# A two-layer hybrid megakernel: the state-space phase unrolled and its side work spread over other engines and DMA

## The chip, the cores and the metric

One Trainium2 core runs one program. The metric is the device time of one execution in microseconds, lower is better. The core has five engines with an instruction queue each: TensorE (PE; its weight loads are shown as PEld), VectorE (DVE), ScalarE (ACT), GpSimd (POOL) and SyncE (SP, which here only issues DMAs). Each engine works through its own list in order and waits on semaphores that other engines or DMAs raise.

## The reference

The input `x` is 4 x 1024 tokens of 128 channels, float32. Eight blocks follow, each `x = x + block(layernorm(x))`: a linear attention, a mixture of 32 narrow experts, a linear recurrence, the same mixture, a selective state-space block, a mixture of 8 experts of width 128, an mLSTM, and the 8 experts again. The state-space block is the one that this change rewrites:

```
xn   = x * rsqrt(mean(x*x) + eps) * norm_scale          # on the layernormed x
hidden, gate = split(xn @ in_w + in_b)                  # 256 channels each
conv = silu(causal depthwise convolution of hidden, 4 taps)
ts, Bm, Cm = split(conv @ xproj_w)                      # 64, 16 and 16 columns
delta = softplus(ts @ dt_w + dt_b)
for t in time:                                          # per channel i and state n, 16 states
    state = exp(-exp(A_log) * delta_t) * state + delta_t * B_t[n] * conv_t
    y_t   = sum over n of state * C_t[n]  + D * conv_t
out  = (y * silu(gate)) @ out_w + out_b
```

In the 8-expert block each token goes to its two best experts and to one shared expert; an expert is `silu(x @ w1) * (x @ w3)`, then `@ w2`.

## The kernel before

All activations stay in SBUF in the tile `X`. The phases run strictly one after another: at the end of a phase every engine raises `phase_done`, and all wait for all four. Within a phase each engine has a hand-written list, interleaved from small pieces.

**The state-space phase** (`ssm_order` and `ssm_vector`, `ssm_pool`, `ssm_scalar`, `ssm_tensor`, lines 1417 to 1795). Channels lie on the 128 partitions in two blocks, time on the free axis. A batch row (1024 steps) is cut in two halves of 512 steps, so there are eight halves, and in each one 16 states times 2 blocks are done: 256 units. I call the two units of one state a step; there are 128 steps. A unit is: ACT writes `exp(negA * delta)` to a PSUM bank (L1695, two banks in rotation); POOL multiplies `du` with the broadcast row of B into `ssm_dbu` (L1613, four buffers); DVE runs the scan over time (L1541) and multiplies by the broadcast row of C, which lies in PSUM (L1552); PE adds the products over the states with an identity matmul (L1780). The rows of B and C come to 128 partitions by a selection matmul on PE (L1766 for B, L1771 for C); B is then copied to SBUF by ACT (L1686), C is read from PSUM. In even halves DVE copies the last column of each unit's state (L1548) so that the next half continues from it.

Between the steps stand the pieces that prepare the next half, at steps that two tables fix (`HALF0`, `HALF1`: piece, and the step on POOL, DVE, PE and ACT): layernorm statistics and normalisation, the projections, the convolution as four matmuls with diagonal weights, silu, the split of the B and C rows into three bfloat16 parts (DVE, L1505 to L1508), softplus (ACT, L1680) with its last additions and `du = delta * conv` on DVE (L1521 to L1529). After a half, DVE forms `y + D * conv` and times the gate (L1560, L1563); after a row PE multiplies by `out_w` (L1790) and DVE adds to `X` (L1571). The first and the last row are written out, the two in the middle are one loop with register-valued waits. At the start of the phase the selection matrix, the diagonal weights and `-exp(A_log)` are built (L1574 to L1580, L1618), and all wait for them.

**The 8-expert phases** (`mlp_*` with `kind == 1`, nine slots of expert work for each of eight groups of 512 tokens). Per slot PE does three groups of three matmuls (lines 859 to 861), DVE three products (L705, L719, L731), ACT a copy, a silu and the rounding of `h` to `hh` (L799, L808, L792), POOL the remainder `hl` (L842). `h`, `hh` and `hl` have two buffers, freed when PE has used them. DVE adds a finished group to `X` (L739) at slot 12 or 3.

**The mLSTM phase** (`ml_*`): eight chunks of 128 steps, four batch rows each. At the start of a chunk DVE copies the chunk of the transposed input to `ml_xc` (L1944) and one of the row sums to `ml_ac` (L1943); PE makes q and k from `ml_xc` (L2206) into one bank, then v and k (L2224).

Of the kernel before, what the change touches and what calls it, by code (L numbers as in the profile page):

```python
# [40 lines left out]
def build(nc, A, out, order=ORDER):  # L41
    ctx = ExitStack()
    with ctx:
# [48 lines left out]
        ssm_D = sb("ssm_D", [P, 2])  # L92
        ml_qk_w = sb("ml_qk_w", [P, 2, MH * MQK])
# [22 lines left out]
        for blk in range(2):  # L116
# [13 lines left out]
        f0s_lo = sb("f0s_lo", [P, 3, P], FP32R, region)  # L130
        st1 = sb("st1", [P, 3, SLOTS1, P], where=region)
# [7 lines left out]
            ("xT", [P, W], FP32), ("qkv", [P, 3, SUP, 3 * C], FP32), ("braw", [65, 4 * C], FP32), ("bp", [65, 3, 4 * C], BF16), ("bias", [65, 4 * C], BF16), ("ones", [65, P], BF16), ("sq", [P, SUP, 2 * C], FP32),  # L139
# [5 lines left out]
        for n, shape, dt in (("xT", [P, W], FP32), ("xh", [P, 2, W], FP32R), ("xl", [P, 2, W], FP32R),  # L145
# [5 lines left out]
                             ("t1", [P, 2, W], FP32), ("h", [P, 2, W], FP32), ("hh", [P, 2, W], FP32R),  # L151
                             ("hl", [P, 2, W], FP32R), ("yT", [P, W], FP32)):
# [11 lines left out]
            ("gs", [P, 2, 2, W], FP32), ("cv", [P, 2, 2, W], FP32), ("ts", [SSM_R, W], FP32), ("v0", [96, W], FP32),  # L164
            ("r", [96, W], FP32), ("bc", [96, 2, W], BF16), ("zb", [P, 2, W], FP32), ("ez", [P, 2, W], FP32), ("uz", [P, 2, W], FP32), ("lz", [P, 2, W], FP32),
            ("delta", [P, 2, 2, W], FP32), ("du", [P, 2, 2, W], FP32), ("negA", [P, 2, SSM_N], FP32),
            ("last", [P, 2 * SSM_N], FP32), ("bs", [P, 2, W], FP32), ("dbu", [P, 4, W], FP32),
            ("st", [P, 4, W], FP32), ("sc", [P, 4, W], FP32), ("y2", [P, 2, W], FP32), ("yb", [P, 2, NT], FP32),
            ("sel1", [96, 32], FP32), ("sel", [96, 32, P], BF16), ("diag", [P, 2, SSM_K, P], FP32))}
# [80 lines left out]
        (s_const, s_diag, s_rms, s_rpow, s_prod, s_evac, s_silu, s_split, s_soft, s_delta, s_du, s_bb, s_bc, s_bs, s_da, s_dbu, s_scan,  # L250
         s_mult, s_acc, s_y, s_y3, s_out, s_oadd, s_pb) = (sem("s_" + n) for n in (
             "const",
             "diag",
             "rms", "rpow",
             "prod", "evac",
             "silu",
             "split",
             "soft",
             "delta", "du",
             "bb", "bc",  # L260
             "bs",
# [110 lines left out]
        def lo_pool(e, k):  # L372
            e.wait_ge(hi_split, k + 1)
            if k < 3:
                nc.gpsimd.tensor_tensor(f0_lo[:, k, :, :], st0[:, k, :, :], f0_hi[:, k, :, :].bitcast(FP32), ALU.subtract)
                kk = I0 if k == 2 else P
                nn = P if k == 2 else I0
                nc.gpsimd.tensor_tensor(f0s_lo[0:kk, k, 0:nn], st0s[0:kk, k, 0:nn], f0s_hi[0:kk, k, 0:nn].bitcast(FP32),
                                        ALU.subtract)
            else:  # L380
                nc.gpsimd.tensor_tensor(f1_lo[:, k - 3, :, :], st1[:, k - 3, :, :], f1_hi[:, k - 3, :, :].bitcast(FP32),
                                        ALU.subtract)
# [141 lines left out]
        class Mlp:  # L524

            def __init__(self, kind, calls):
# [4 lines left out]
                self.steps = 9 if kind == 0 else 12  # L531
                self.slot0 = sum(NSUP * (SLOTS0 if c == 0 else SLOTS1) for c in calls)
# [26 lines left out]
        def mlp_order(m, lane, fori, prep, parts, back, late, finish):  # L559

            L = m.slots
            stages = m.stages[lane]

# [22 lines left out]
            def body(it, is_first, last):  # L586
                for q in range(2 * L):
# [10 lines left out]
                    if q == m.finish_odd_at and not is_first:  # L598
                        finish(it * 2 - 1, 1)
                    if q == m.finish_at:  # L600
# [21 lines left out]
        def mlp_vector(e, m, ln0):  # L622
# [85 lines left out]
            def gated(par, j, q, mm, rr):  # L708
                b, K, routed = (par * m.slots + q) % 2, m.width(q), q < m.routed
                e.wait_ge(m_silu, mm + (CREDIT + 1))  # L710
                e.wait_ge(m_up, mm + 1)
                if not routed:
                    e.wait_ge(m_hl, mm + (CREDIT - 1))
                dst = (D["t1"] if routed else D["h"])[0:K, b, :]
# [7 lines left out]
            def weighted(par, j, q, mm, rr):  # L722
# [3 lines left out]
                if q < m.routed:  # L726
                    if m.kind == 0:
                        e.wait_ge(m_bc, rr + 1)
                    e.wait_ge(m_hl, mm + (CREDIT - 1))
                    by = WB[b][:, :] if m.kind == 0 else D["wb"][:, slot % 3, :]  # L730
                    nc.vector.tensor_tensor(D["h"][:, b, :], D["t1"][:, b, :], by, ALU.mult).then_inc(m_h, 1)  # L731
# [18 lines left out]
        def mlp_scalar(e, m, ln0):  # L750
# [37 lines left out]
            def round_h(par, j, q, mm, rr):  # L788
                b, K = (par * m.slots + q) % 2, m.width(q)
                e.wait_ge(m_h, mm + (CREDIT + 1))  # L790
                e.wait_ge(m_down, mm + (CREDIT - 1))
# [31 lines left out]
        def mlp_pool(e, m, ln0):  # L823
# [14 lines left out]
            def front(par, j, q, mm, rr):  # L838
                b, K = (par * m.slots + q) % 2, m.width(q)
                e.wait_ge(m_hh, mm + 1)  # L840
                e.wait_ge(m_down, mm + (CREDIT - 1))
# [5 lines left out]
        def mlp_tensor(e, m, ln0):  # L847
# [75 lines left out]
            def back(par, j, q, mm):  # L923
                b, K = (par * m.slots + q) % 2, m.width(q)
# [69 lines left out]
        def lin_vector(e, ln0):  # L994
            D = lin
            V = nc.vector
            V.memset(D["ones"][:, :], 1.0)
# [4 lines left out]
            for k, ins in enumerate((  # L1002
                    lambda: V.tensor_copy(D["bp"][:, 0, :], D["braw"][:, :]),
                    lambda: V.tensor_tensor(D["braw"][:, :], D["braw"][:, :], D["bp"][:, 0, :], ALU.subtract),
                    lambda: V.tensor_copy(D["bp"][:, 1, :], D["braw"][:, :]),
                    lambda: V.tensor_tensor(D["bp"][:, 2, :], D["braw"][:, :], D["bp"][:, 1, :], ALU.subtract))):
                ins().then_inc(l_bias, 1)
                e.wait_ge(l_bias, k + 2)
            for k in range(3):
                last = V.tensor_copy(D["bias"][32 * k:32 * k + 1, :], D["bp"][32 * k:32 * k + 1, k, :])  # L1010
# [275 lines left out]
        def rnn_vector(e, ln0):  # L1286
            D = rnn

            def stage(s, i, b, par):
                if s == 0:  # L1290
                    ln_vector_stats(e, i + ln0, i)
                elif s == 1:
                    ln_vector_norm(e, i + ln0, i)
            spectral_vector(e, stage)

# [24 lines left out]
        def rnn_pool(e, ln0):  # L1320
            def todo(tau, tile):
# [4 lines left out]
                if 5 <= tau <= 7:  # L1326
                    lo_pool(e, tau - 2)
            unrolled(3, todo)
# [18 lines left out]
        def rnn_tensor(e, ln0):  # L1347
# [50 lines left out]
            for i in range(NSUP):  # L1398
# [3 lines left out]
                for k in range(SUP):  # L1402
# [17 lines left out]
        HALF1 = [("bias", 0, 0, 0), ("h0", 0, 0, 1), ("h1", 0, 0, 1), ("g0", 0, 3, 4), ("g1", 0, 3, 4), ("c0", 0, 5, 6), ("c1", 0, 6, 7),  # L1420
                 ("silu", 0, 0, 8), ("ts", 0, 9, 10), ("bc", 0, 10, 11), ("split", 12, 0, 0), ("dt0", 0, 11, 12),
                 ("dt1", 0, 12, 13), ("soft", 0, 0, 13), ("delta", 14, 0, 0)]
        HALF0 = [("stats0", -6, 0, 0), ("rms0", -5, 0, 0), ("norm0", -4, -3, -2), ("stats1", -3, 0, 0), ("rms1", -2, 0, 0),
# [3 lines left out]
        RESULT_AT = 2  # L1427
        PRODUCTS = {"norm0": -2, "norm1": -1, "h0": 0, "h1": 1, "g0": 2, "g1": 3, "c0": 4, "c1": 5, "ts": 6, "bc": 7,
                    "dt0": 8, "dt1": 9}

        def ssm_order(fori, lane, prep, far, front, back, finish, result):

            def prepare(half, b, at, what):
                prep(what, b, half, at + PRODUCTS.get(what, 0))

            for piece in HALF0:
                prepare(0, 0, 2, piece[0])  # L1440
            far(0, 0, 0)
            far(0, 0, 1)
            front(0, 0, 0)

            def body(b, is_first, last):
                for q in range(2 * SSM_N):
# [935 lines left out]
```

## Time and profile before

| what | value |
|---|---|
| median of 3 runs | 2683.12 us (2675.41 to 2697.95) |
| the profiled execution's own time | 2677.16 us |
| its span, first to last instruction | 2675.4 us |
| PE busy | 2164.8 us, 81% |
| DVE busy | 1733.3 us, 65% |
| ACT busy | 1370.7 us, 51% |
| POOL busy | 1113.0 us, 42% |
| mean granted TensorE clock | 0.876 of 2.4 GHz |
| DMA | 12.50 MB, nearly all in the first 50 us |

A busy share over the whole span mixes eight phases with different limits, so it says little; the phases have to be read one by one. The span is cut there by the first and last instructions of each phase: state-space 964 to 1700 us, the 8 experts 1700 to 1995 and 2385 to 2675, mLSTM 1995 to 2385.

### The profile page before, as it was taken

How to read it: one execution, taken by the hardware profiler on the slowest of the kernel's cores; microseconds unless marked ns; L12 is line 12 of the kernel's file. 1: busy time of each engine (PE TensorE's matmuls, PEld its weight loads, DVE VectorE, ACT ScalarE, POOL GpSimd, SP SyncE). 2: the span in 40 equal slices, each digit the busy share in tenths (PEclk: the TensorE clock that was granted, in tenths of full speed). 3: DMA queues.
4: the chain of work that ended last, by engine and by line, in shares of the span. 5: the costliest groups of instructions: out<-in, count | busy, mean ns of one | idle time of the engine just before them, and what ended most of it. 6: DMA issues, size and time to landing. Idle time of an engine off the chain costs nothing. (4 is left out here: it accounts for less than half of the span.)

```text
span 2675.4 us, 31789 instructions
## 1 busy us (share of the span) xinstructions
PE 2164.8 (81%) x8749; PEld 1312.8 (49%) x8749; DVE 1733.3 (65%) x3968; ACT 1370.7 (51%) x2360; POOL 1113.0 (42%) x914
## 2 busy tenths in 40 slices
PE   7699999779999966677766785688864899868887
PEld 5566677546666732233332242355542455545554
DVE  6566666626666637978979879576665245537665
ACT  5366666415666636555545655366643223316665
POOL 3155555404555534544534545244430122224444
PEclk9699999779999988889878898799986668969999
DMA  5000000000000000000000000000000000000000
GB/s 133 1 1 1 1 0 1 1 0 1 1 1 0 1 0 0 1 0 0 1 1 0 0 0 1 0 1 1 0 0 0 1 1 0 0 0 5 9 8 12
DMA packets 12980, 12.50 MB, mean 5 GB/s; under 512 B 3216, under 2 KB 10670, under 8 KB 12846
## 3 DMA queue, kind: packets, MB, share of 16 engines
q1 hardware_dynamic: 12846, 10.97, 1.5%
q8 instruction: 52, 0.85, 0.1%
q14 instruction: 82, 0.67, 0.1%
HBM read 8.87 MB, written 2.10 MB: 4 GB/s over the span
## 5 line engine op out<-in xcount | busy, mean ns | idle before, releaser
L842 POOL TENSOR_TENSOR mlp_hl<-mlp_h,mlp_hh 128x512 fp32r<-128x512 f32 (+1 forms) x416 | 538.3, 1294 | 633.8 <-ACT mlp_hh L792 633.0
L1613 POOL TENSOR_TENSOR ssm_dbu<-ssm_du,ssm_bs 128x512 f32<-128x512 f32 x256 | 321.1, 1276 | 313.1 <-ACT ssm_bs L1686 209.2
L792 ACT ACTIVATE mlp_hh<-mlp_h 128x512 fp32r<-128x512 f32 (+1 forms) x416 | 262.3, 630 | 353.5 <-PE bank L861 292.7
L859 PE MATMUL bank<-mlp_xh,f_hi 128*128 128x512 f32 x800 | 353.7, 442 | 79.3 <-DVE mlp_t L719 38.5
L716 DVE SCALAR_TENSOR_TENSOR mlp_t<-bank,bu_sb,mlp_sil 128x512 f32<-128x512 f32 x256 | 191.9, 750 | 212.2 <-ACT mlp_sil L805 197.5
L861 PE MATMUL bank<-mlp_xh,f_lo 128*128 128x512 f32 x800 | 321.4, 402 | 0.0
L860 PE MATMUL bank<-mlp_xl,f_hi 128*128 128x512 f32 x800 | 321.3, 402 | 0.0
L1695 ACT ACTIVATE bank<-ssm_delta,ssm_negA 128x512 f32<-128x512 f32 x256 | 173.5, 692 | 212.3 <-DVE ssm_st L1541 212.1
L1780 PE MATMUL bank<-ssm_sc,ident 128*128 128x512 f32 x512 | 277.3, 669 | 0.8 <-DVE ssm_sc L1552 0.8
L859 PEld LDWEIGHTS bank<-mlp_xh,f_hi 128*128 128x128 f32 x800 | 154.9, 194 | 182.2 <-ACT mlp_sil L808 53.0
L859 PE MATMUL bank<-mlp_hh,f_hi 128*128 128x512 f32 x400 | 206.5, 516 | 7.9 <-POOL mlp_hl L842 7.7
L805 ACT ACTIVATE mlp_sil<-bank,bg_sb 128x512 f32<-128x512 f32 (+1 forms) x272 | 185.9, 684 | 35.4 <-PE bank L861 34.0
L731 DVE TENSOR_TENSOR mlp_h<-mlp_t,bank 128x512 f32<-128x512 f32 x256 | 176.1, 688 | 30.4 <-DVE mlp_t L716 21.3
L1771 PE MATMUL bank<-ssm_bc,ssm_sel 96*128 96x512 bf16 x128 | 55.1, 430 | 172.1 <-DVE ssm_sc L1552 172.1
L459 POOL TENSOR_TENSOR ln_rstd<-ln_var,minus_half 128x4 f32<-128x4 f32 x64 | 65.5, 1023 | 289.2 <-DVE ln_var L455 279.4
L1552 DVE TENSOR_TENSOR ssm_sc<-ssm_st,bank 128x512 f32<-128x512 f32 x256 | 166.1, 674 | 12.4 <-PE bank L1771 12.4
L861 PEld LDWEIGHTS bank<-mlp_xh,f_lo 128*128 128x128 f32 x800 | 154.4, 193 | 36.4
L860 PEld LDWEIGHTS bank<-mlp_xl,f_hi 128*128 128x128 f32 x800 | 156.0, 195 | 23.3
L1780 PEld LDWEIGHTS bank<-ssm_sc,ident 128*128 128x128 f32 x512 | 107.4, 215 | 118.0 <-issue 107.2
L1541 DVE TENSOR_TENSOR_SCAN ssm_st<-bank,ssm_last,ssm_dbu 128x512 f32<-128x512 f32 x128 | 157.2, 1267 | 11.9 <-ACT bank L1695 8.3
L1541 DVE TENSOR_TENSOR_SCAN ssm_st<-bank,ssm_dbu 128x512 f32<-128x512 f32 x128 | 150.4, 1210 | 22.2 <-ACT bank L1695 12.9
L860 PE MATMUL bank<-mlp_hl,f_hi 128*128 128x512 f32 x400 | 160.6, 402 | 0.0
(424 smaller groups left out, 4154.5 us busy)
## 6 DMA issues: line engine op xcount, KB each, us to landing
X<-in_L_attn_a_x SPq DMA_DIRECT2D x4, 512.0 KB, 5.5
out<-X SPq DMA_DIRECT2D x8, 256.0 KB, 2.0
st<-in_L_ffn_w SPq DMA_DIRECT2D x3, 512.0 KB, 5.2
ssm_in_w<-in_L_attn_a_in_w SPq DMA_DIRECT2D x1, 256.0 KB
lin_qkv_w<-in_L_attn_a_qkv_w SPq DMA_DIRECT2D x1, 192.0 KB, 3.8
ssm_out_w<-in_L_attn_a_out_w SPq DMA_DIRECT2D x1, 128.0 KB
lin_braw<-in_L_attn_a_qkv_b SPq DMA_DIRECT2D x1, 97.5 KB
ssm_xbc<-in_L_attn_a_xproj_w SPq DMA_DIRECT2D x3, 32.0 KB
```

Source lines behind the costliest of these rows:

```text
L716: ins = nc.vector.scalar_tensor_tensor(dst, UB[b][0:K, :], bu_sb[0:K, q:q + 1], D["sil"][0:K, b, :], ALU.add, ALU.mult)
L731: nc.vector.tensor_tensor(D["h"][:, b, :], D["t1"][:, b, :], by, ALU.mult).then_inc(m_h, 1)
L792: nc.scalar.activation(D["hh"][0:K, b, :], D["h"][0:K, b, :], ACT.Copy).then_inc(m_hh, 1)
L805: ins = nc.scalar.activation(D["sil"][0:K, b, :], GB[b][0:K, :], ACT.Silu, bias=bg_sb[0:K, q:q + 1])
L842: nc.gpsimd.tensor_tensor(D["hl"][0:K, b, :], D["h"][0:K, b, :], D["hh"][0:K, b, :].bitcast(FP32), ALU.subtract).then_inc(m_hl, 1)
L859: nc.tensor.matmul(dst, weights(k, q, 0), hi, start=start, stop=False)
L860: nc.tensor.matmul(dst, weights(k, q, 0), lo, start=False, stop=False)
L861: return nc.tensor.matmul(dst, weights(k, q, 1), hi, start=False, stop=stop)
L1541: nc.vector.tensor_tensor_scan(D["st"][:, ring, :], DABANK[blk][:, :], D["dbu"][:, ring, :], last if half else 0.0, ALU.mult, ALU.add).the ...
L1613: nc.gpsimd.tensor_tensor(D["dbu"][:, (2 * n + blk) % RING, :], D["du"][:, half, blk, :], D["bs"][:, n % 2, :], ALU.mult).then_inc(s_dbu, 1)
L1695: nc.scalar.activation(DABANK[blk][:, :], D["delta"][:, half, blk, :], ACT.Exp, scale=D["negA"][:, blk, n:n + 1]).then_inc(s_da, 1)
L1780: nc.tensor.matmul(YBANK[blk][:, :], ident[:, :], D["sc"][:, (2 * n + blk) % RING, :], start=(n == 0), stop=(n == SSM_N - 1)).then_inc(s_a ...
```

## The change

- The eight halves of the state-space phase are written out; there is no loop. One table (`SSM_AT`) fixes the step of each piece, the same for all halves.
- B rows: ACT's copy of the 32 B and C rows in float32 (`ssm_v`) is stored to DRAM by SP, and SP loads two rows at a time, broadcast to 128 partitions (512 KB), into one of two buffers, each when POOL has used the one before last. PE's B matmul and ACT's copy are gone.
- Three PSUM banks for the decays instead of two, six `ssm_dbu` buffers instead of four; POOL works two steps ahead instead of one.
- Off DVE: the B and C split goes to ACT (casts) and POOL (subtractions), softplus's last additions and `du` to POOL, in two blocks each; the normalised rows to ACT, the gating product to POOL. Softplus's max and abs are read by ACT straight from PSUM.
- On DVE, a step waits until both its scans have completed; then one copy takes the last columns of both blocks (128x2), then come the two products. The result's addition to `X` is at step 13, PE's at 10.
- The selection matrix (DVE) and the diagonal weights (POOL) are built in the recurrence phase; the selection matrix has only C's 16 columns.
- 8 experts: three buffers for `h`, `hh`, `hl`; DVE's additions to `X` one slot later.
- mLSTM: PE reads q's and k's input in place from `ml_xT`; the two copies are on POOL, and the wait for them stands before the weights of a chunk.
- In the first phase the split bias uses another tile's space.

```diff
-        YBANK, BBANK, CBANK, DABANK, PROD = banks[0:2], banks[2], banks[3], banks[4:6], banks[6:8]
-        UNITS, RING, DA_RING = 2 * SSM_N, 4, 2
+        YBANK, CBANK, DABANK, PROD = banks[0:2], banks[2], banks[3:6], banks[6:8]
+        UNITS, RING, DBU_RING, HALVES_S = 2 * SSM_N, 4, 6, 2 * NB
+        GROUP, GROUPS = 2, SSM_N // 2
```

The table: each piece and its step within a half, by engine.

```diff
+            "tensor": [("h", -1), ("c0", 1), ("c1", 2), ("g", 3), ("ts", 6), ("bc", 7), ("dt", 8), ("result", 10), ("norm", 13)],
+            "scalar": [("h", 0), ("c0", 2), ("c1", 3), ("g", 5), ("silu", 6), ("ts", 7), ("xn0", 7), ("bc", 8), ("dt", 9),
+                       ("exp", 10), ("ln", 11), ("mid", 11), ("xn1", 12), ("norm", 14)],
+            "vector": [("stats0", 2), ("rms0", 3), ("scale0", 5), ("stats1", 6), ("rms1", 7), ("scale1", 9), ("w", 11), ("result", 13)],
+            "gpsimd": [("y0", 1), ("y1", 2), ("pow0", 3), ("rpow0", 4), ("bias", 5), ("pow1", 7), ("rpow1", 8), ("rest", 9),
+                       ("low", 12), ("sum", 12), ("delta", 13), ("du", 14)]}
```

SyncE's list in the phase.

```diff
+        def ssm_sync(e):
+            for c in range(HALVES_S):
+                e.wait_ge(s_evac, product(c, "bc") + 1)
+                e.dma_start(ssm_rows[c % 2], ssm["v0"][0:SSM_N, :]).then_inc(s_sent, 16)
+                e.wait_ge(s_sent, 16 * (c + 1))
+                for g in range(GROUPS):
+                    G = c * GROUPS + g
+                    if G > 1:
+                        e.wait_ge(s_dbu, 2 * GROUP * (G - 1))
+                    e.dma_start(ssm["bs"][:, G % 2, :, :],
+                                ssm_rows[c % 2, g * GROUP:(g + 1) * GROUP, :].rearrange("(a n) t -> a n t", a=1).to_broadcast([P, GROUP, W])
+                                ).then_inc(s_bs[G % 2], 16)
```

A step on VectorE (`ssm_vector`).

```diff
+            def back(c, n):
                 for blk in range(2):
+                    u = c * UNITS + 2 * n + blk
+                    e.wait_ge(s_da, u + 1)
+                    e.wait_ge(s_dbu, u + 1)
+                    V.tensor_tensor_scan(D["st"][:, u % RING, :], DABANK[u % 3][:, :], D["dbu"][:, u % DBU_RING, :],
+                                         D["last"][:, 2 * n + blk:2 * n + blk + 1] if c % 2 else 0.0,
+                                         ALU.mult, ALU.add).then_inc(s_scan, 1)
+                if n == 0 and c:
+                    finish(c - 1)
+                u = c * UNITS + 2 * n
+                e.wait_ge(s_scan, u + 2)
+                if c % 2 == 0:
+                    V.tensor_copy(D["last"][:, 2 * n:2 * n + 2], D["st"][:, u % RING:u % RING + 2, W - 1])
+                e.wait_ge(s_bc, c * SSM_N + n + 1)
                 for blk in range(2):
+                    u = c * UNITS + 2 * n + blk
+                    if u >= RING:
+                        e.wait_ge(s_acc, u + 1 - RING)
+                    V.tensor_tensor(D["sc"][:, u % RING, :], D["st"][:, u % RING, :], CBANK[:, :], ALU.mult).then_inc(s_mult, 1)
```

The pieces that end the preparation of a half, on GpSimd (`ssm_pool`) and on ScalarE (`ssm_scalar`).

```diff
+                elif what == "low":
+                    e.wait_ge(s_mid, c + 1)
...
+                    G.tensor_tensor(D["bc"][64:96, c % 2, :], D["r"][64:96, :], D["bc"][64:96, c % 2, :], ALU.subtract).then_inc(s_low, 1)
+                elif what == "sum":
+                    e.wait_ge(s_ln, c + 1)
+                    for blk in range(2):
+                        G.tensor_tensor(D["lz"][:, blk, :], D["zr"][:, blk, :], D["lz"][:, blk, :], ALU.add).then_inc(s_sum, 1)
+                elif what == "delta":
...
+                        G.tensor_tensor(D["delta"][:, c % 2, blk, :], D["lz"][:, blk, :], D["ez"][:, blk, :],
+                                        ALU.subtract).then_inc(s_delta, 1)
...
+                elif what == "ln":
+                    e.wait_ge(s_exp, c + 1)
+                    S.activation(D["lz"][:, :, :], D["uz"][:, :, :], ACT.Ln).then_inc(s_ln, 1)
+                elif what == "mid":
+                    e.wait_ge(s_rest, c + 1)
+                    for j in (1, 2):
+                        last = S.activation(D["bc"][32 * j:32 * (j + 1), c % 2, :], D["r"][32 * j:32 * (j + 1), :], ACT.Copy)
+                    last.then_inc(s_mid, 1)
```

The 8 experts: the wait of ScalarE's rounding and of GpSimd's remainder, with `ring` 3 there and 2 in the 32 experts.

```diff
-                e.wait_ge(m_down, mm + (CREDIT - 1))
+                e.wait_ge(m_down, mm + (CREDIT + 1 - m.ring))
```

The mLSTM: q and k on TensorE (`ml_tensor`, `pre`).

```diff
-                e.wait_ge(g_xc, c + 1)
-                nc.tensor.matmul(TB[:, :], D["qk_pad"][:, k % 2, k // 2, :], D["xc"][:, par, :], start=True,
+                nc.tensor.matmul(TB[:, :].rearrange("p (b t) -> p b t", b=NB), D["qk_pad"][:, k % 2, k // 2, :],
+                                 D["xT"][:, :].rearrange("p (b t) -> p b t", b=NB)[:, :, bass.ds(c * P, P)], start=True,
```

## Rows read from the trace of the kernel before

**Rows 1.** Busy time per stretch: stretch, length, PE, PEld, DVE, ACT, POOL (instructions), clock, DMA

```profile
964.00:1700.00 736.00, 516.39 (x1216) 221.07 (x1216) 593.57 (x894) 388.71 (x591) 352.86 (x284) 0.86 0.00 1
...
1700.00:1995.00 295.00, 233.47 (x889) 145.95 (x889) 191.95 (x563) 172.29 (x304) 115.71 (x99) 0.91 0.00 1
1995.00:2385.00 390.00, 307.13 (x1880) 177.47 (x1880) 177.20 (x533) 109.28 (x232) 86.35 (x66) 0.73 0.00 1
```

**Rows 2.** Order of time, VectorE: start, duration, operation, count [idle before]

```profile
1021.55 2.44 DVE L1541 TENSOR_TENSOR_SCAN ssm_st<-bank,ssm_dbu 128x512 f32<-128x512 f32 x2 [1.45 <-POOL ssm_dbu L1613]
...
1122.89 2.45 DVE L1541 TENSOR_TENSOR_SCAN ssm_st<-bank,ssm_last,ssm_dbu 128x512 f32<-128x512 f32 x2
1125.26 1.26 DVE L1552 TENSOR_TENSOR ssm_sc<-ssm_st,bank 128x512 f32<-128x512 f32 x2
1126.44 2.45 DVE L1541 TENSOR_TENSOR_SCAN ssm_st<-bank,ssm_last,ssm_dbu 128x512 f32<-128x512 f32 x2
...
1683.18 2.45 DVE L1541 TENSOR_TENSOR_SCAN ssm_st<-bank,ssm_last,ssm_dbu 128x512 f32<-128x512 f32 x2
```

**Rows 3.** Groups by line, 964 to 1700: count, busy us, mean ns, idle before

```profile
L1613 POOL TENSOR_TENSOR ssm_dbu<-ssm_du,ssm_bs 128x512 f32<-128x512 f32 x256 | 321.1, 1276 | 313.1 <-ACT ssm_bs L1686 209.2 <-DVE ssm_du L1529 75.9 <-DVE ssm_st L1541 27.7
...
L1552 DVE TENSOR_TENSOR ssm_sc<-ssm_st,bank 128x512 f32<-128x512 f32 x256 | 166.1, 674 | 12.4 <-PE bank L1771 12.4
...
L1602 POOL TENSOR_TENSOR X<-X,ssm_out_b 128x1024 f32<-128x1024 f32 (+1 forms) x4 | 9.4, 2342 | 0.0
...
L459 POOL TENSOR_TENSOR ln_rstd<-ln_var,minus_half 128x4 f32<-128x4 f32 x8 | 8.1, 1014 | 32.4 <-DVE ln_var L455 32.4
```

**Rows 4.** Order of time, VectorE: two instructions, the second waiting for the first

```profile
1093.76 1.23 DVE L1524 SCALAR_TENSOR_TENSOR ssm_delta<-ssm_zb,ssm_lz 128x1024 f32<-128x1024 f32 x1 [0.20 <-ACT ssm_lz L1680]
1095.02 1.23 DVE L1527 TENSOR_TENSOR ssm_delta<-ssm_delta,ssm_ez 128x1024 f32<-128x1024 f32 x1
```

**Rows 5.** Order of time, VectorE: start of phase; layernorm statistics; a result's second addition

```profile
970.81 0.18 DVE L1580 TENSOR_SCALAR ssm_negA<-ssm_negA 128x32 f32<-128x32 f32 x1 [4.23 <-POOL ssm_diag L1618]
...
1087.40 0.86 DVE L445 BATCH_NORM_STATS2 ln_stats<-X 128x6 f32<-128x128 f32 x4
...
1207.30 0.69 DVE L1571 TENSOR_TENSOR X<-X,bank 128x512 f32 x1 [3.12 <-PE bank L1790]
```

**Rows 6.** Single lines, VectorE: count, ns min/median/max, first and last start

```profile
L455 DVE TENSOR_SCALAR ln_var<-ln_mv x64: 155/164/1281, 8.3 to 2599.9; 128x4 f32<-128x4 f32 x64
L1548 DVE COPY ssm_last<-ssm_st x128: 124/136/148, 1023.9 to 1622.6; 128x1 f32<-128x1 f32 x128
```

**Rows 7.** Order of time, TensorE: convolution, a plain step

```profile
1051.51 3.60 PE L1736 MATMUL bank<-ssm_hp,ssm_diag 128*128 128x512 f32 x8
...
1059.04 0.38 PE L1771 MATMUL bank<-ssm_bc,ssm_sel 96*128 96x512 bf16 x1
1059.25 1.88 PE L1780 MATMUL bank<-ssm_sc,ident 128*128 128x512 f32 x4
```

**Rows 8.** Busy time per stretch: two of 10 us within the state-space phase

```profile
1170.00:1180.00 10.00, 4.45 (x6) 1.48 (x6) 9.93 (x11) 6.24 (x9) 2.48 (x2) 0.57 0.00 0
1660.00:1670.00 10.00, 6.34 (x18) 2.42 (x17) 10.00 (x12) 5.36 (x9) 6.83 (x6) 1.00 0.00 0
```

**Rows 9.** DMA issues: count, KB each, median us from issue to landing

```profile
X<-in_L_attn_a_x SPq DMA_DIRECT2D x4, 512.0 KB, 5.5
out<-X SPq DMA_DIRECT2D x8, 256.0 KB, 2.0
```

**Rows 10.** Waits, 1700 to 1995: us in total, times, longest

```profile
ACT mlp_hh L792 <- PE bank L861: 61.8, 56, 2.3
...
PE bank L859 <- DVE mlp_t L719: 18.0, 11, 3.1
PE bank L859 <- ACT mlp_sil L808: 17.0, 23, 1.8
```

**Rows 11.** The tile `ml_xc`: who waited for it (us, times)

```profile
PE bank L2206: 17.0, 8
```

More of the change, by code:

```diff
@@ L562, in mlp_order @@
             stages = m.stages[lane]
+            behind = 1 if lane == "vector" and m.kind == 1 else 0
             def at_slot(part, it, slot):
@@ L1473, in started, with product, turned @@
-        def started(b, half):
-            return isinstance(b, int) and b == 0 and half == 0
+        YBANK, CBANK, DABANK, PROD = banks[0:2], banks[2], banks[3:6], banks[6:8]
+        UNITS, RING, DBU_RING, HALVES_S = 2 * SSM_N, 4, 6, 2 * NB
+        GROUP, GROUPS = 2, SSM_N // 2
+        PRODUCTS = ["h0", "h1", "c0", "c1", "g0", "g1", "ts", "bc", "dt0", "dt1"]
+        def product(c, what):
+            return 22 * (c // 2) + 2 + 10 * (c % 2) + PRODUCTS.index(what)
+        def turned(b, u):
+            return 22 * b + u
@@ new lines, in build, with ssm_order, piece @@
+        SSM_FIRST = {
[4 rows of a table added]
+        LN_PIECES = ("stats0", "rms0", "scale0", "stats1", "rms1", "scale1", "pow0", "pow1", "rpow0", "rpow1", "xn0", "xn1", "norm")
+        DONE_PIECES = ("result", "bias")
+        def ssm_order(lane, prep, ahead, front, back):
+            def piece(what, c):
+                if what in LN_PIECES:
+                    if c % 2 == 0 and c // 2 < NB:
+                        prep(what, c // 2)
+                elif what in DONE_PIECES:
+                    if c % 2 == 0 and c > 1:
+                        prep(what, c // 2 - 1)
+                elif what in ("y0", "y1"):
+                    prep(what, c)
+                elif c < HALVES_S:
+                    prep(what, c)
+            for what in SSM_FIRST[lane]:
+                prep(what, 0)
+            if lane == "tensor":
+                prep("h", 1)
+            for n in range(ahead):
+                front(0, n)
+            for c in range(HALVES_S):
+                for q in range(SSM_N):
+                    if lane == "gpsimd":
+                        for what, at in SSM_AT[lane]:
+                            if at == q:
+                                at_turn(piece, what, c)
+                    if c * SSM_N + q + ahead < HALVES_S * SSM_N:
+                        front(*divmod(c * SSM_N + q + ahead, SSM_N))
+                    back(c, q)
+                    if lane != "gpsimd":
+                        for what, at in SSM_AT[lane]:
+                            if at % SSM_N == q:
+                                at_turn(piece, what, c + (at < 0))
@@ new lines, in at_turn @@
+        def at_turn(piece, what, c):
+            if what in LN_PIECES:
+                piece(what, c + 2 if c % 2 == 0 else -1)
+            elif what in DONE_PIECES:
+                piece(what, c if c % 2 == 0 else -1)
+            elif what in ("y0", "y1"):
+                if c:
+                    piece(what, c - 1)
+            else:
+                piece(what, c + 1)
+        def ssm_sync(e):
+            for c in range(HALVES_S):
+                e.wait_ge(s_evac, product(c, "bc") + 1)
[8 more added lines that the diff above has]
+                                ).then_inc(s_bs[G % 2], 16)
@@ L1588, in ssm_pool, with prep @@
+            V.memset(D["hp"][:, 0, :, 0:SSM_K - 1], 0.0).then_inc(s_const, 1)
+            ssm_order("vector", prep, 0, nothing, back)
+            finish(HALVES_S - 1)
+            prep("result", NB - 1)
         def ssm_pool(e, ln0):
             D = ssm
-            def prep(what, b, half, at):
-                i = b * 2 + int(what[-1]) if what[-1] in "01" else None
-                if what[:-1] == "stats":
+            G = nc.gpsimd
+            def prep(what, c):
+                if what[:-1] in ("pow", "rpow"):
+                    i = c * 2 + int(what[-1])
+                if what[:-1] == "pow":
+                    if i:
+                        e.wait_ge(xn_ready, i + ln0)
@@ L2325, in _ @@
             setup_sync(e)
+            ssm_sync(e)
             e.wait_ge(phase_done, 4 * (len(order) - 1))
```

610 lines of the change are left out of this document (276 added, 334 removed), and 7 rows, old and new, of tables (HALF0, SSM_FIRST).

## The prediction

> **What bounds the kernel now.** I first cut the busy times by phase [rows 1]. The state-space phase is the longest, 736 us, and the only one where VectorE is busiest (594 us); TensorE has 516, GpSimd 353. In the 8-expert and mLSTM phases TensorE leads, and the change touches little there, so the state-space phase decides.
>
> The order of time on VectorE shows the floor [rows 2]. Where nothing interferes, two scans start 3.55 us after the last two, and the two products lie between: VectorE has no gap. 128 such steps make 454 us, but from the first scan (1021.55) to the end of the last step (1683.18 + 3.55) lie 665 us. The missing 211 us are VectorE's other work and its waits, and this is what the change attacks. GpSimd's idle time says which coupling is tight: 209 of 313 us were spent on ScalarE's copy of the B row [rows 3].
>
> **The change, part by part.** I build the new loop from VectorE's list, which stays the longest, and then add what makes it wait.
>
> *The step.* Both scans must now have completed before anything follows. Before, a product started 2.37 us after its pair of scans, 0.08 before the pair's end at 2.45 [rows 2]; where VectorE waits for its own instruction, the next one starts 0.03 after the end (1093.76 + 1.23, then 1095.02) [rows 4]. So each step loses 0.11 us. In even halves one copy replaces two; each put about 0.06 between neighbours, so 0.06 comes back. Steps of 3.66 (64 of them) and 3.60 (64) make 464.6 us, 11 more than now.
>
> *VectorE's side work that stays in the loop.* One softplus operation over 1024 columns, 1.23 us [rows 4], 7 times: 8.6. The two `y + D * conv`, priced as the product of equal size, 0.67 [rows 3], 1.4 together, 7 times: 9.8. Layernorm statistics: 0.86 [rows 5] and about ten tiny operations at 0.164 (the median of one such [rows 6]), 2.5, 6 times: 15. Two additions to X at 0.69 [rows 5], 3 times: 4.1. Sum 37.5, so VectorE alone needs 502 us.
>
> *Waits on TensorE.* A plain step costs it 0.22 for the C row and 1.88 for the sums [rows 7]; the B row's matmul goes. VectorE needs the next C row 3.66 + 2.45 = 6.1 us after the previous products. The first convolution fits: 0.22 + 1.88 + 3.60, next C row at 5.9. The second comes on top: 1.88 + 3.60 + 0.22 later it is 11.6, needed at 9.8: 1.8 us, 7 times, 12.6. The result is 32 small matmuls; half of them take 3.12 + 0.69 = 3.8 [rows 5], so 7.6: next C row after 0.22 + 1.88 + 7.6 + 0.22 = 9.9 against 6.1, 3.8 us, 3 times, 11.4. VectorE's own addition comes three steps later and waits no more.
>
> *Waits on GpSimd.* It does 256 products as now; 1.276 us each, with pairs about 2.5 [rows 3]. Per half it newly does 10 more of such size (12.8 us), in even halves also the bias (2.35) and four small powers (about 1 each) [rows 3]. That is 53 to 59 us against VectorE's 63: not the bound on average. But "low", "sum", "delta" and "du" come together: 7 x 1.28 plus three steps' products, 16.6 us, where VectorE takes 10.9. It falls 5.7 behind; its lead is at most two steps, 7.3, of which the wait for ScalarE's logarithm and casts takes a part. Between 0 and 5.7 I take 2.7, in the four halves without a result to hide it: 10.8.
>
> *The transposed input* is copied by ScalarE just before the first decay of the next half: about 0.6 us, 3 times: 2.
>
> *The shared port.* A 128x4 operation of VectorE takes 164 ns as a rule and up to 1281; the old 128x1 copy never more than 148 in 128 calls [rows 6]. So some small operations are held for about one GpSimd instruction, and one column is not. The new copy has two. Bounds: 0 to 64 x 1.12 = 71 us. I take 10, nearer the copy's row: when GpSimd has caught up, its products are released by these very scans, so little of one is left when the copy comes; when it lags, VectorE would wait for it anyway. The softplus operation may be held too: half an instruction, 0.6, 7 times, 4. The Trainium skill (SBUF — State Buffer, Who interferes with whom) says that copies in a two-port mode, and operations with two SBUF inputs, take a port pair that GpSimd uses too, and that the later one waits; VectorE: DVE Perf Modes (What auto-detection actually checks) admits a copy when its outermost dimension that isn't one is even, which two columns are. The rows agree that there is such a holding, and no row shows a copy of two columns; by the rule the copy term would lie towards the 71.
>
> *The clock.* At 4.45 us busy of 10 the granted clock was 0.57, at 6.34 it was 1.00 [rows 8]; a plain step's TensorE work falls by a tenth. I allow 10 us.
>
> *The broadcast.* Landing: 256 KB took 2.0, 512 KB 5.5 [rows 9]; the load is 512 KB. Each buffer is used for two steps (7.3 us) while the other fills, so a load may take up to 2 x 7.26 - 5.0 = 9.5 us: hidden, 0. SyncE's store of the rows comes after the last group's load and five steps before its use. If that cover goes, it is a rival below.
>
> *The head.* Statistics no longer wait for the diagonals (VectorE idled 4.23 before `negA`, then 971.03 instead of 964 [rows 5]): about -6.5. But `du` now ends seven GpSimd operations after the logarithm instead of three of VectorE's at 1.23: +6. Together 0; the tail +1. ScalarE loses the B copies, whose cover it was. The diagonals and selection move into idle time of the recurrence: 0, or +0.3.
>
> Loop: 502 + 12.6 + 11.4 + 10.8 + 2 + 10 + 4 + 10 = 563 instead of 665: -102, phase -101.
>
> *8 experts.* ScalarE waited 61.8 us for TensorE to free `hh`, and TensorE 17.0 for silu and 18.0 for VectorE's product [rows 10]. The third buffer removes the first; of the silu waits, those behind a table load (up to 1.8, eight times) stay, and the routing chain behind the 18.0 too. I take 4 of 0 to 17 per phase: -8. *mLSTM.* TensorE waited 17.0 us in 8 places for `ml_xc` [rows 11]; nothing else is late there; between 0 and 17, -15. GpSimd's copies end long before the weights. The bias tile: 0.
>
> Sum: -124. Against the profiled execution's own 2677 us (6 below the median of 2683) this is **2553 us**.
>
> **Rivals.** (1) *The copy is held by GpSimd* at most steps: 64 x 1.12 instead of 10: 2614, or some 2590 if half. For it: the 1281; against: the 148, and the release by scans. 14%.
>
> (2) *TensorE stays at the lower of its two levels, 1.2 GHz.* A plain step is then about 4.0 us of TensorE work, over 3.63: 128 x 0.4 = 47; the convolutions cost 3.5 more each, 7 x 7 = 49: 2650. For: the 0.57; against: a TensorE that lags is busy without pause, and the clock came back each time. 10%.
>
> (3) *The broadcast comes late, and the kernel is slower.* From 9.5 us of landing GpSimd waits at each of 64 groups, half of the excess each time. To eat 124 us, 1.9 per group, it takes 13.4 us; at 16 the period is (16 + 5.0) / 2 = 10.5, +207: 2760. For: no row reads one 4 KB piece 128 times. Against: 5.5 for the same bytes in the crowded start. 5%.
>
> (4) *The waits overlap each other or vanish*, and the experts gain their full 17: 2553 - 61 + 10 = 2500. 9%.
>
> **How the numbers follow.** The forecast, 2515 to 2590, gets 62%. The range 2495 to 2625 reaches from (4) over all of (1); outside stay most of (2), (3) and a little on the fast side, together under 20%. About 1%, 27 us, is what a measurement can tell from no change. Faster by more: the forecast, (1), (4) and most of (2), 91%; within: the rest of (2), 5%; slower: 4%.
>
> **What would show it.** The state-space phase near 635 us, plain steps 3.6 to 3.7 apart; the copy's median near 150 ns (right) or a microsecond (rival 1); VectorE's idle before scans under "POOL dbu" at steps 13 to 15, before products under TensorE at steps 4 and 12; GpSimd idle on DMA under 10 us in all; 512 KB landing under 9 us; mLSTM 15 us shorter. It is wrong if steps without side work are longer than 4 us.

## The result

The changed kernel takes 2584.51 us (median of 4 runs, 2565.76 to 2599.66) against 2683.96: a ratio of 0.964, 95% interval 0.956 to 0.971. The forecast was 2553 with a range of 2495 to 2625. The time lies in the range, but the way there was another than the sum's. Executions more than 1.5% above the fastest of their kernel, e5's profile among them, count in none of the ratios and averages below.

The profiled execution took 2599.66 us, 77.5 less than the one before; it is the slowest of the four, and by the medians the kernel gave 99. The terms below are read from the profiles, so they explain the 77.5. By phase, in the columns of [rows 1]: recurrence, state-space, 8 experts, mLSTM, 8 experts.

```profile
492.70:591.90 99.20, 76.76 (x316) 52.34 (x316) 47.36 (x165) 23.10 (x69) 25.68 (x23) 0.68 0.00 1
965.80:1653.70 687.90, 468.62 (x1088) 202.23 (x1088) 593.02 (x737) 345.39 (x496) 438.85 (x356) 0.88 0.15 50
1653.70:1930.30 276.60, 234.28 (x888) 146.51 (x888) 215.75 (x530) 167.04 (x303) 118.73 (x96) 0.91 0.00 1
1930.30:2319.40 389.10, 319.12 (x1881) 185.33 (x1881) 178.48 (x540) 110.16 (x231) 92.26 (x82) 0.70 0.00 1
2319.40:2595.60 276.20, 231.89 (x888) 144.68 (x888) 215.44 (x530) 167.06 (x303) 118.67 (x96) 0.93 0.02 7
```

Before, cut at the same events (the last engine's end of a phase), the state-space phase took 735.9 us, and the other four:

```profile
492.10:588.60 96.50, 73.16 (x316) 50.98 (x316) 45.02 (x164) 23.05 (x69) 19.87 (x15) 0.72 0.00 1
1699.00:1986.50 287.50, 233.24 (x888) 145.77 (x888) 185.61 (x529) 171.01 (x303) 114.75 (x96) 0.92 0.00 1
1986.50:2380.60 394.10, 307.37 (x1881) 177.65 (x1881) 182.18 (x556) 110.15 (x231) 86.11 (x66) 0.72 0.00 0
2380.60:2673.20 292.60, 235.21 (x888) 147.72 (x888) 188.93 (x530) 171.08 (x303) 116.20 (x96) 0.92 0.02 7
```

So the state-space phase gave 48 us where I had forecast 101; the experts gave 11 and 16 where I had 4 each; mLSTM gave 5, not 15; the recurrence cost 2.7.

The state-space row of the changed kernel holds the riddle. VectorE is as busy as before, 593 us [rows 1], although a sixth of its instructions is gone. The groups by line show what filled the space (count, busy us, mean ns, idle before; they answer to [rows 3]):

```profile
L1659 POOL TENSOR_TENSOR ssm_dbu<-ssm_du,ssm_bs 128x512 f32<-128x512 f32 x256 | 317.8, 1267 | 68.9 <-DVE ssm_st L1573 68.9
...
L1587 DVE TENSOR_TENSOR ssm_sc<-ssm_st,bank 128x512 f32<-128x512 f32 x256 | 163.8, 680 | 14.5 <-PE bank L1828 7.9 <-issue 4.6
...
L1581 DVE COPY ssm_last<-ssm_st 128x2 f32<-128x2 f32 x64 | 87.8, 1371 | 2.1
```

64 copies of two columns are 87.8 us of "busy" time, 1.37 each. The old one-column copy took 0.136 [rows 6]. Their spread (ns min/median/max) says that few of them carry the sum, so the median that I had named as the test would have missed it:

```profile
L1581 DVE COPY ssm_last<-ssm_st x64: 168/284/10047, 1024.7 to 1579.0; 128x2 f32<-128x2 f32 x64
```

The longest, in order of time: first VectorE, then GpSimd in the same stretch.

```profile
1090.42 2.33 DVE L1573 TENSOR_TENSOR_SCAN ssm_st<-bank,ssm_dbu 128x512 f32<-128x512 f32 x2
1092.78 10.05 DVE L1581 COPY ssm_last<-ssm_st 128x2 f32<-128x2 f32 x1
1102.74 1.27 DVE L1587 TENSOR_TENSOR ssm_sc<-ssm_st,bank 128x512 f32<-128x512 f32 x2
```

```profile
1085.57 2.49 POOL L1634 TENSOR_TENSOR ssm_lz<-ssm_zr,ssm_lz 128x512 f32<-128x512 f32 x2
1088.02 2.50 POOL L1659 TENSOR_TENSOR ssm_dbu<-ssm_du,ssm_bs 128x512 f32<-128x512 f32 x2
1090.47 2.55 POOL L1641 TENSOR_TENSOR ssm_delta<-ssm_lz,ssm_ez 128x512 f32<-128x512 f32 x2
1092.97 2.51 POOL L1659 TENSOR_TENSOR ssm_dbu<-ssm_du,ssm_bs 128x512 f32<-128x512 f32 x2
1095.43 2.49 POOL L1646 TENSOR_TENSOR ssm_du<-ssm_delta,ssm_cv 128x512 f32<-128x512 f32 x2
1097.86 4.93 POOL L1659 TENSOR_TENSOR ssm_dbu<-ssm_du,ssm_bs 128x512 f32<-128x512 f32 x4
1105.29 2.50 POOL L1659 TENSOR_TENSOR ssm_dbu<-ssm_du,ssm_bs 128x512 f32<-128x512 f32 x2 [2.49 <-DVE ssm_st L1573]
```

The copy starts at 1092.78 and ends at 1102.83; GpSimd works without a break from 1085.57 to 1102.80 and then idles 2.49 us, because a scan has to free one of the six `ssm_dbu` buffers first. The copy lets eight further GpSimd instructions go first and ends when GpSimd has nothing left that it may do. GpSimd runs ahead of a VectorE that it holds itself, until the six buffers are full. 25 of the 64 copies were held over 0.4 us, 79.2 us together; each ended 23 to 29 ns after the end of a GpSimd instruction. The 11 of 2.5 us and more ended where GpSimd then idled; of the 14 shorter ones (up to 1.3), 12 ended where its next instruction was already running and two in a pause of 0.08 us.

The Trainium skill (SBUF — State Buffer, Who interferes with whom) says that the one who issues first keeps the shared ports for its whole instruction. The hold is here as it says; that it outlasts eight more instructions is measured here and stands in no sentence of that section.

### The profile page after: what moved, and what is told of

Same layout as the page of the kernel before. It is cut to its first block and busy times, and to the rows that moved or that the text cites. A ratio compares the mean times of both kernels' runs of the same rounds, so it can differ in the third digit from the quotient of the medians.

```text
span 2597.9 us, 30279 instructions
## 1 busy us (share of the span) xinstructions
PE 2130.9 (82%) x8621; PEld 1301.3 (50%) x8621; DVE 1787.1 (69%) x3799; ACT 1319.2 (51%) x2265; POOL 1217.2 (47%) x1010
## 5 line engine op out<-in xcount | busy, mean ns | idle before, releaser
L1659 POOL TENSOR_TENSOR ssm_dbu<-ssm_du,ssm_bs 128x512 f32<-128x512 f32 x256 | 317.8, 1267 | 68.9 <-DVE ssm_st L1573 68.9
L744 DVE TENSOR_TENSOR mlp_h<-mlp_t,mlp_wb 128x512 f32<-128x512 f32 x128 | 173.4, 1354 | 0.6
L874 PE MATMUL bank<-mlp_hh,f_lo 128*128 128x512 f32 x400 | 159.7, 399 | 0.0
```

What stands on the lines that cost most here:

```text
L744: nc.vector.tensor_tensor(D["h"][:, slot % m.ring, :], D["t1"][:, b, :], by, ALU.mult).then_inc(m_h, 1)
L874: return nc.tensor.matmul(dst, weights(k, q, 1), hi, start=False, stop=stop)
L1659: G.tensor_tensor(D["dbu"][:, u % DBU_RING, :], D["du"][:, c % 2, blk, :], D["bs"][:, g % 2, n % GROUP, :], ALU.mult).then_inc(s_dbu, 1)
```

## The experiments

I call the loop the time from the first scan to the end of the last product: 665.3 us before, 618.6 after. VectorE's time in it, worked out from the profiles of five kernels (each instruction's time after the end of the one ahead of it; us):

| | before | after | e1: one column | e3: four buffers | e7: combined |
|---|---|---|---|---|---|
| scans | 300.5 | 296.9 | 297.3 | 297.6 | 297.8 |
| products | 153.2 | 158.3 | 158.6 | 158.5 | 153.4 |
| last columns | 6.9 | 87.5 | 13.5 | 30.6 | 7.0 |
| layernorm statistics | 11.1 | 20.7 | 29.7 | 18.8 | 28.4 |
| other work | 101.1 | 21.2 | 20.9 | 20.9 | 20.7 |
| idle | 92.5 | 34.1 | 41.1 | 41.9 | 25.0 |
| loop | 665.3 | 618.6 | 561.1 | 568.4 | 532.3 |

**e1, two copies of one column.**

```diff
-                    V.tensor_copy(D["last"][:, 2 * n:2 * n + 2], D["st"][:, u % RING:u % RING + 2, W - 1])
+                    for k in range(2):
+                        V.tensor_copy(D["last"][:, 2 * n + k:2 * n + k + 1], D["st"][:, u % RING + k, W - 1:W])
```

> The changed kernel with one difference: in even halves the copy of 128x2 is written as two copies of 128x1; the wait for both scans stays. Theory H (the 128x2 copy needs the port that GpSimd holds, a one-column copy does not): all 128 copies take 0.12 to 0.15 us, the copies' total falls from 87.8 to about 17 us, some 2 to 3 us at each of the eight long holds come back as waits for ssm_dbu, and the state-space loop falls from 618.6 to 555 to 570 us, the run to about 2525 to 2540. Rival R (VectorE would have waited for GpSimd's burst anyway): the copies are short, but the scans behind them wait for ssm_dbu as long as the copies were held, and the loop stays at 600 us or more.

The loop fell by 57 us to 561.1. That this is within 2 us of my sum's 563 is partly chance: the statistics took 29.7 us where the sum has 15, and idle time 41.1 where it has 51 for waits, clock and the softplus hold. The ratio to before is 0.953 (0.945 to 0.961); its interval overlaps that of the changed kernel, so the gain over that kernel is read from the traces' loops. No copy is held any more:

```profile
L1582 DVE COPY ssm_last<-ssm_st x128: 143/146/155, 1033.0 to 1530.1; 128x1 f32<-128x1 f32 x128
```

At the place of the 10.05 us the scans now wait 0.56 and 1.01 us for GpSimd:

```profile
1102.34 2.46 DVE L1573 TENSOR_TENSOR_SCAN ssm_st<-bank,ssm_dbu 128x512 f32<-128x512 f32 x2 [0.56 <-POOL ssm_dbu L1660]
...
1107.26 2.50 DVE L1573 TENSOR_TENSOR_SCAN ssm_st<-bank,ssm_last,ssm_dbu 128x512 f32<-128x512 f32 x2 [1.01 <-POOL ssm_dbu L1660]
```

So the hold was no cover of a wait that was due anyway: H stands, R falls. The median of 2564 is less of a gain than the 2525 to 2540 expected; in the profiled execution mLSTM took 421 us (see below).

**e2, the two-column copy in the kernel before.** The one difference is that copy, taken after both scans; the products behind it wait for both scans too.

> The kernel before with one difference: in even halves both scans are waited for and one copy of 128x2 takes both last columns, as in the changed kernel. H: a copy that meets a running GpSimd product is held; GpSimd idles 313 us of this phase, so holds are short, single ones up to 1.3 us, the 64 copies together 25 to 60 us instead of 17, and the loop of 665 us gets 10 to 40 us longer. If only the changed kernel's burst of GpSimd work makes the hold (rival): every copy takes 0.17 to 0.3 us, the loop stays within 5 us of 665.

In the one run the 64 copies took 29.1 us, the loop 685.3, 20 us longer than before (the copies 22 us more, the products 7.5, other work and waits less). So the two-column copy is held in this kernel too; but with the old GpSimd list, which pauses often, none was held longer than 1.30:

```profile
L1549 DVE COPY ssm_last<-ssm_st x64: 169/170/1296, 1030.5 to 1646.0; 128x2 f32<-128x2 f32 x64
```

**e3, four `ssm_dbu` buffers instead of six.**

```diff
-        UNITS, RING, DBU_RING, HALVES_S = 2 * SSM_N, 4, 6, 2 * NB
+        UNITS, RING, DBU_RING, HALVES_S = 2 * SSM_N, 4, 4, 2 * NB
```

> The changed kernel with four ssm_dbu buffers instead of six. H with the hold lasting until GpSimd runs out of work that it may do: GpSimd can run two products less ahead of the held VectorE, so each of the eight long holds (5.4 to 10.0 us) gets up to 2.5 us shorter, the copies' total falls from 87.8 to 65 to 75 us; what VectorE gains there it may lose waiting for products, so the loop lies between 605 and 625 us. Rival (a hold lasts a fixed time or ends with the running instruction): the total of the copies stays at 85 to 90 us.

The direction held, the size was far beyond what I expected: copies 30.6 us, loop 568.4. Only three of 64 copies were held for more than one GpSimd instruction, the longest 3.61 us. That the two further buffers, added to decouple GpSimd from VectorE, cost 50 us is the clearest sign of how a hold ends: the less GpSimd may do ahead, the sooner it pauses.

**e12, one copy of three columns.** The last columns lie in threes for it; the middle one is not used.

```diff
-                    V.tensor_copy(D["last"][:, 2 * n:2 * n + 2], D["st"][:, u % RING:u % RING + 2, W - 1])
+                    r = u % RING
+                    V.tensor_copy(D["last"][:, 3 * n:3 * n + 3],
+                                  D["st"][:, :, :].rearrange("p r w -> p (r w)")[:, r * W + W - 1:(r + 2) * W:W // 2])
```

> The changed kernel with the one copy of an even half over three columns instead of two (the last of the first state, a column halfway, the last of the second; the middle one is not used). [...] In numbers, theory E (an odd number of columns is not held): each copy 0.13 to 0.2 us, all 64 together 8 to 13 us, the loop 550 to 565 us. Rival (any copy of more than one column is held): the copies together 70 to 90 us, the loop 605 to 622 us.

```profile
L1582 DVE COPY ssm_last<-ssm_st x64: 168/284/10065, 1027.4 to 1585.0; 128x3 f32<-128x3 f32 x64
```

Held as before, 90.3 us in all, loop 622.0: theory E falls. The Trainium skill (VectorE: DVE Perf Modes, What auto-detection actually checks) lets a copy within SBUF take both ports when the outermost counts of source and destination are both even or equal, and three and three are equal: the two and three columns held here agree with it. The prediction gives only the first half of this condition; that one column is free is measured here.

The copy of two columns reads two buffers of `ssm_st`. That this is what gets it held is unlikely: the 128x4 operation of [rows 6], which reads one tile, took 1281 ns twice in the kernel before, and both times it ended 26 or 27 ns after a GpSimd instruction, as the held copies do.

**e4, the experts and mLSTM alone, on the kernel before.** The diff's parts for these phases, nothing of the state-space phase.

> The kernel before with the parts outside the state-space phase alone: three buffers for h, hh and hl and the later addition in the 8 experts, q and k in place and the copies on GpSimd in mLSTM. My forecast said -4 us for each of the two phases of experts and -15 for mLSTM; the profile of the changed kernel says -11, -16 and -5. If the profile of the changed kernel holds, the experts take 276 us each instead of 287.5 and 292.6, and mLSTM between 379 (clock as before) and 390 us instead of 394; the run 25 to 45 us less than before.

The ratio is 0.992 (0.987 to 0.996). The experts took 272.6 and 277.3 us, 15 less each; mLSTM 409.3, 15 more, where 379 to 390 was expected.

**e11, the 8 experts without the later addition**, on the combined version e7 below (`behind = 0`).

> The combined version with the 8 experts' addition to X in its old slot; the three buffers stay. If the gain of the two phases (some 13 us each) is the third buffer's: both stay at 274 to 280 us. If it is the later addition's: both return to 285 to 295 us.

279.4 and 271.3 us, no longer in sum than with it (274.4 and 277.3): the gain is the third buffer's.

**e5, e6: mLSTM put back**, beside the changed kernel.

> The changed kernel unaltered, as the measure for the three beside it: about 0.963 of the kernel before. mLSTM took 389 us in its first profile and 409 to 421 us in three other kernels with the same mLSTM phase, 377 and 394 us in two with the old one; I expect 390 to 420 us again.

> The changed kernel with mLSTM as before (q and k read from ml_xc, the copies on VectorE, the wait before q). Theory C (with the 17 us of waits gone, TensorE spends more of the phase at 1.2 GHz, and the phase gets longer, not shorter): mLSTM falls back to 375 to 395 us, with chunks of 29 to 31 us at a granted clock near 0.9 instead of 36 to 40 us near 0.62; the run is 10 to 25 us faster than the changed kernel. Rival (the removed wait is worth its 17 us, and the long phases were chance): mLSTM gets 10 to 17 us longer, the run too.

Ratios to before: 0.967 (0.960 to 0.975) as changed, 0.971 (0.963 to 0.979) with the old mLSTM. Neither expected shift is seen.

**e8, reading in place but still waiting**, on the kernel before.

> The kernel before with one difference: q and k read their input in place from ml_xT; the copies stay on VectorE and the wait for them stays before q. It tells the strided reading from the removed wait. Theory C: the waits of about 17 us stay, mLSTM stays at 375 to 395 us with most chunks near 30.8 us at 0.89, and the run within 0.5% of before. Rival (reading four strips of 128 columns is what makes TensorE slower or lowers its clock): mLSTM 400 to 430 us, the run 10 to 30 us slower.

1.003 (1.001 to 1.005), mLSTM 399.1 us: between the two expectations for the phase, and for the run the first. So the strided reading, with the wait left in place, costs some 0.3% of the run by the timed runs, 8 us, about half of the 17 us that the removed wait was to bring; whether it costs as much without the wait was not tried.

**e7, a combined version.** Beside the old mLSTM (of the table's lines only the changed entries are shown):

```diff
-                u = c * UNITS + 2 * n
-                e.wait_ge(s_scan, u + 2)
-                if c % 2 == 0:
-                    V.tensor_copy(D["last"][:, 2 * n:2 * n + 2], D["st"][:, u % RING:u % RING + 2, W - 1])
-                e.wait_ge(s_bc, c * SSM_N + n + 1)
                 for blk in range(2):
                     u = c * UNITS + 2 * n + blk
+                    e.wait_ge(s_scan, u + 1)
+                    if c % 2 == 0:
+                        V.tensor_copy(D["last"][:, 2 * n + blk:2 * n + blk + 1], D["st"][:, u % RING, W - 1:W])
+                    if blk == 0:
+                        e.wait_ge(s_bc, c * SSM_N + n + 1)
...
-("rms1", 7), ("scale1", 9)          # vector
+("rms1", 8), ("scale1", 10)
-("pow1", 7), ("rpow1", 8)           # gpsimd
+("pow1", 8), ("rpow1", 9)
```

> A version that follows from the first experiments: the changed kernel with the last columns taken by two 128x1 copies, each after its own scan (and the first product after the first scan's end alone), the second layernorm's rms and scale one step later (VectorE 8 and 10, GpSimd 8 and 9), and mLSTM as before. From the 561 us of the loop with two copies: plain steps 3.69 to 3.55 to 3.6, 128 x 0.1 = 13 us less, and about 8 of the 11.4 us of waits for ln_rstd less: 540 us. Run about 2500 to 2530, 0.93 to 0.945 of the kernel before, if theories H and C hold; about 2540 if C falls.

2515 us, a ratio of 0.938 (0.932 to 0.944), on the chip on which the changed kernel stood at 0.967. The loop is 532.3: products follow the scans as they did before the change, waits for `ln_rstd` fell from e1's 11.4 to 1.3.

**e10, e9: the combined version, without and with the changed mLSTM.**

> The combined version unaltered (two 128x1 copies, each after its own scan; second layernorm one step later; mLSTM as before), as the measure for the three beside it: about 0.938 of the kernel before, 2515 us, its loop 532 us.

> The combined version with mLSTM as in the changed kernel (q and k in place, copies on GpSimd). Two earlier results disagree: profiles showed mLSTM 10 to 20 us longer in this form, the timed runs of the pair with and without it did not differ. Theory C (the removed wait comes back as TensorE time at 1.2 GHz): mLSTM takes 389 to 421 us against 377 to 396, and the run is 0 to 20 us slower than the combined version. Rival (the removed wait is worth its 17 us): the run is 10 to 17 us faster.

0.944 (0.937 to 0.951) and 0.932 (0.922 to 0.942); the intervals overlap, and the profiles say 391.8 us of mLSTM without it and 389.1 with it. Faster than the changed kernel both; which of the two is better is not settled.

## Why the prediction came out as it did

**The bound and the plain step: right.** VectorE stays the longest list. Steps without side work are 3.69 us apart in odd halves (3.66 forecast):

```profile
1113.61 2.45 DVE L1573 TENSOR_TENSOR_SCAN ssm_st<-bank,ssm_last,ssm_dbu 128x512 f32<-128x512 f32 x2
1116.09 1.28 DVE L1587 TENSOR_TENSOR ssm_sc<-ssm_st,bank 128x512 f32<-128x512 f32 x2
1117.29 2.45 DVE L1573 TENSOR_TENSOR_SCAN ssm_st<-bank,ssm_last,ssm_dbu 128x512 f32<-128x512 f32 x2
```

**The shared port: the step that failed.** I gave the copies 10 us beyond their 0.06, they were held for 77 (87.8 less 64 x 0.17), and I took one GpSimd instruction, 1.12, as the most that one can be held. That upper bound was wrong too: the longest hold spans nine GpSimd instructions, the one that was running and eight more. The price of rival 1, 64 x 1.12 = 71, is near the measured 77, but by chance: not most copies were held a little, but eight long. My argument against it, that GpSimd's products are released by these scans and so little of one is left, is true in plain steps (39 copies took 0.22 on average) and false in the burst, which I had costed in the paragraph above as a wait of VectorE. I added the two terms as if they were apart; the burst is what holds the copy, and while VectorE is held GpSimd extends the burst by the products of coming steps.

**Waits on TensorE: the place right, the size too large.** 24 us forecast, 14.3 measured: 7.9 for the C row (7.4 of it in steps with the result), 4.6 in step 4 of odd halves (shown as "issue"), 1.8 for the sums at a half's end. The holds hid some: with one-column copies the C row's wait rises to 11.2.

**GpSimd's burst** cost 4.9 us of waits for `ssm_dbu` in the loop, 6.5 in e1, 10.8 forecast. **A wait that I left out:** the second layernorm's `ln_rstd`, 8.3 us; GpSimd's own list waits there for ScalarE's first normalised rows.

```profile
DVE ssm_st L1573 <- POOL ssm_dbu L1659: 17.3, 7, 12.4
DVE ssm_ms L1539 <- POOL ln_rstd L469: 8.3, 3, 3.9
DVE ssm_sc L1587 <- PE bank L1828: 7.9, 4, 2.5
DVE ssm_sc L1587 <- issue: 4.6, 3, 1.5
```

(Us in total, times, longest; the 12.4 in the first row is the wait before the first scan.)

**The broadcast: hidden, as forecast.** 512 KB land in 3.6 us, 4.9 at most, below the 9.5 that would hurt, and no idle time of GpSimd's products ended with one (all 68.9 us ended with a scan): rival 3 falls. The view of the tile `ssm_bs` (its issues in ns; VectorE's wait in it is for products):

```profile
L1524 SPq DMA_DIRECT2D ssm_bs<-ssm_rows x64: 319/320/434, 1004.3 to 1615.2; - x64
...
who waited for it (us, times):
  DVE ssm_st L1573: 17.3, 7
...
DMA to landing us min/median/max: 3.3/3.6/4.9
```

**Head and tail: right** (2 us less and 0.6 more).

**Experts: mis-sized.** I took 4 us a phase and left the waits for silu behind table loads in place. The waits for silu fell much further (us in total, times, longest; against 17.0, 23, 1.8 in [rows 10]), and ScalarE's wait of 61.8 us for `hh` is not among the phase's larger waits any more:

```profile
PE bank L872 <- DVE mlp_t L732: 19.6, 14, 2.6
PE bank L872 <- ACT mlp_sil L821: 6.3, 8, 1.1
```

That is 10.7 of the 11 to 16. As I read it, not shown by itself: the third buffer lets ScalarE's rounding go ahead, so the silu behind it comes early enough even with a table load.

**mLSTM: the wait went, the time did not.** No wait for `ml_xc` is left [rows 11], but TensorE's busy time rose from 307 to 319 us as the mean granted clock fell from 0.72 to 0.70. Two chunks of the changed kernel with the same work:

```profile
2063.96:2103.89 39.93, 38.44 (x214) 21.70 (x212) 15.60 (x46) 9.81 (x25) 12.22 (x11) 0.61 0.00 1
2170.80:2197.80 27.00, 25.41 (x215) 15.09 (x213) 15.62 (x46) 9.81 (x25) 10.44 (x10) 1.00 0.00 0
```

and two of the kernel before:

```profile
2129.68:2172.47 42.79, 39.45 (x212) 22.34 (x213) 15.99 (x48) 9.81 (x25) 9.65 (x7) 0.58 0.00 1
2207.03:2237.82 30.79, 27.84 (x213) 16.14 (x213) 15.99 (x48) 9.81 (x25) 9.64 (x7) 0.89 0.00 0
```

At the upper level (1.00, 2.4 GHz) throughout, a chunk takes 27.0 us, 3.8 less than the one before at 0.89 (whose wait was 2.1); but it runs there less often. Over six profiles each (e8 is neither form), mLSTM took 401 us on average in the new form (389 to 421) and 389 in the old (377 to 396). The timed pairs e5/e6 and e9/e10 see no difference. So the 17 us are not won; whether some are lost stays open, and so does what makes the clock fall: TensorE was busy for 38.4 of 39.9 us in the one slow chunk and for 39.5 of 42.8 in the other. Cut where the granted clock changes, the changed kernel shows 30.7 us at the upper level and then 58.0 at the lower one (0.50, 1.2 GHz), with TensorE busy in all of the latter:

```profile
2041.86:2072.58 30.72, 29.23 (x251) 17.22 (x252) 13.83 (x44) 12.16 (x31) 4.42 (x9) 1.00 0.01 1
2072.58:2130.61 58.03, 58.03 (x280) 31.98 (x276) 20.87 (x63) 12.89 (x32) 17.08 (x12) 0.50 0.00 1
```

The kernel before, whose TensorE waits at each chunk [rows 11], goes up and down in its later chunks:

```profile
2212.50:2236.39 23.89, 22.37 (x202) 13.66 (x200) 12.98 (x37) 8.73 (x24) 9.64 (x7) 1.00 0.00 0
2236.39:2243.22 6.83, 5.40 (x12) 2.48 (x12) 2.97 (x13) 1.01 (x2) 0.00 (x0) 0.50 0.00 0
```

All six profiles of the new form have a stretch of 58.0 us at the lower level with TensorE busy throughout; in the six of the old form no stretch at the lower level is longer than 47.8 (busy 45.6). This turns against rival 2's argument that a busy TensorE gets its clock back.

**Recurrence: +2.7**, with TensorE busy 76.8 us instead of 73.2 at a granted clock of 0.68 instead of 0.72; the selection matrix costs VectorE 1.21 us, after which it still idles.

Together: the loop's error of +55 us (copies +67, VectorE's own work with its short gaps +12, waits, softplus hold and clock -23), head -2, experts -19, mLSTM +10 and recurrence +3 make up the 47 between the forecast sum of -124 and the profiled -77.5. That the time still lies in the range is in part luck: the experts and the waits gave back 42 of the 67 us that the copies cost.

Three figures of the prediction do not follow from its own terms, and nothing above rests on them: the steps come to 10 us more than before, not 11; rival 1 at half its price gives 2579, not 2590; and the 2500 of rival 4 leaves out the 26 us of the experts that it names.

## What to carry to other kernels

A tiny VectorE copy can be the costliest instruction of a loop if it shares a port with a GpSimd that works without pause: read the maximum and the sum of its durations, not the median, and give it a form that is never held, which here was one column. Work moved to GpSimd and deeper buffers for it lengthen such a hold; price them together with it, not one by one. A wait taken from a TensorE whose clock goes up and down is not yet time won: compare the stretch at each of the two levels.

## What was not expected of the hardware

- A held copy of VectorE waited through up to eight further GpSimd instructions, 10.05 us; it got in within 23 to 29 ns of the end of one. Why some of the shorter holds ended between two GpSimd instructions that followed without a gap was not tried.
- A copy of 128x2 or 128x3 float32 is held (168 ns to 10 us), one of 128x1 never was in 128 calls of e1 (at most 155 ns), beside the same GpSimd work.
- Other VectorE operations of the loop are held too, up to 1.22 us for the 128x4 products of the statistics: that term is 20.7 us where 15 were forecast, and 29.7 in e1.
